# The first expert stage of a two-layer attention and MoE kernel: loop and owner loads

## The edit

The loop of 2 passes goes away on TensorE, ScalarE, VectorE and SyncE: all 39 steps and the tail are written out, with step numbers known when the program is built, so waits compare with constants. The owners are loaded by 16, 16 and 7 ahead of steps 0, 16 and 32, each once (48 loads of a value per engine become 39), and the check that a loaded owner lies between 0 and 7 is left out. The work inside a step stays.

```diff
-        BODY = 2 * RING
...
-        def owners_from(eng, first, back, count):
+        OWNERS = 16
+
+        def owners_from(eng, first):
 
             _, values = nc.values_load_multi_w_load_instructions(
-                T.owner[0:1, ds(first, count + back)], engines=[eng.engine], min_val=0, max_val=E - 1)
-            return lambda n: values[n + back]
-
-        HEAD, BACK = RING - 1, 3
+                T.owner[0:1, first:min(first + OWNERS, SLOT_TILES)], engines=[eng.engine], min_val=0, max_val=E - 1,
+                skip_runtime_bounds_check_because="an owner counts the experts that begin at or below a tile, less one")
+            return values
 
         def steps(step, experts=True, tail=2):
 
 
             def run(eng):
-                def some(first, back, count, start):
-                    owner = owners_from(eng, first, back, count) if experts else None
-                    for n in range(count):
-                        step(start + n, (n if back == 0 else HEAD + n) % RING, lambda ago, n=n: owner(n - ago))
-                some(0, 0, HEAD, 0)
-                with eng.Fori(0, (SLOT_TILES - HEAD) // BODY) as it:
-                    some(it * BODY + (HEAD - BACK), BACK, BODY, it * BODY + HEAD)
-                if experts:
-                    owner = owners_from(eng, SLOT_TILES - BACK, BACK, 0)
-                for n in range(tail):
-                    step(SLOT_TILES + n, (SLOT_TILES + n) % RING, lambda ago, n=n: owner(n - ago))
+                owner = {}
+                for n in range(SLOT_TILES + tail):
+                    if experts and n % OWNERS == 0 and n < SLOT_TILES:
+                        for i, value in enumerate(owners_from(eng, n)):
+                            owner[n + i] = value
+                    step(n, n % RING, lambda ago, n=n: owner[n - ago])
+                    if experts:
+                        owner.pop(n - 2, None)
             return run
```

## What the kernel has to compute

```python
def _L0_ffn_ref(x, gate_w, gate_b, up_w, up_b, gp_w, gp_b, down_w, down_b):
    scores = softmax(xf @ gate_w.T + gate_b, axis=-1)
    top_w, top_idx = lax.top_k(scores, 2)
    top_w = top_w / (top_w.sum(-1, keepdims=True) + 1e-20)
    comb = zeros((N, 8)).at[arange(N)[:, None], top_idx].add(top_w)
    def step(acc, p):                       # one of the 8 experts, F = 408
        uw, ub, gw, gb, dw, db, w = p
        h = silu((xf @ gw.T + gb) * (xf @ uw.T + ub))
        return acc + w[:, None] * (h @ dw.T + db), None
    ...
x = x + _L0_xattn_ref(layernorm(x), ctx, ctx, ...)
x = x + _L0_ffn_ref(layernorm(x), ...)
x = x + _L1_xattn_ref(ctx, ctx, layernorm(x), ...)
x = x + _L1_ffn_ref(layernorm(x), ...)
```

## Where the time went without the edit

| | before |
|---|---|
| median of 3 runs | 907.24 us |
| the profiled execution, its own time | 909.6 us |
| its span | 907.6 us |
| mean granted TensorE clock over the span | 0.828 |
| TensorE matmuls busy | 654.7 us (72%) |
| VectorE busy | 644.1 us (71%) |
| ScalarE busy | 515.8 us (57%) |
| GpSimd busy | 379.4 us (42%) |

### Profiler output for the unedited kernel

The page is one execution under the profiler, slowest core; times in us unless marked ns, Lnnn a source line. Parts: engine busy times, 40 slices in busy tenths (PEclk is TensorE's granted clock), DMA queues, the critical chain, the costliest instruction groups (busy, mean ns, idle before and its releaser), DMA issues. The chain is left out here.

```text
span 907.6 us, 24666 instructions
## 1 busy us (share of the span) xinstructions
PE 654.7 (72%) x7977; PEld 557.1 (61%) x7978; DVE 644.1 (71%) x1754; ACT 515.8 (57%) x1009; POOL 379.4 (42%) x429
## 2 busy tenths in 40 slices
PE   5789999999470535869958995166676333999887
PEld 3459998999370435869958994144455311577665
DVE  7957777777669823858856884356668479699977
ACT  4657777667331223858856884044452179788853
POOL 6345555555453453747756500777706100000000
PEclk9889999999655555989988998579995555899989
DMA  7897879880230063223322411122200030000002
GB/s 210 94 124 109 115 111 109 108 104 0 56 93 0 6 162 98 77 60 85 87 69 63 58 37 50 50 67 70 67 0 1 1 99 0 1 0 0 0 25 69
DMA packets 78419, 57.55 MB, mean 63 GB/s; under 512 B 13824, under 2 KB 73632, under 8 KB 78208
## 3 DMA queue, kind: packets, MB, share of 16 engines
q1 hardware_dynamic: 71360, 42.65, 25.9%
q0 software_dynamic: 5824, 13.51, 6.2%
q10 hardware_dynamic: 1152, 0.33, 0.2%
HBM read 26.10 MB, written 9.39 MB: 39 GB/s over the span
## 5 line engine op out<-in xcount | busy, mean ns | idle before, releaser
L897 POOL DMA_INDIRECT part_xs<-rows_dram,part_source x78 | 80.8, 1036 | 63.3 <-PE experts_xt_ps L1217 39.4
L401 POOL TENSOR_TENSOR front_split<-front_probs,front_split 128x512 bf16<-128x512 f32 x64 | 72.9, 1160 | 80.3 <-ACT front_probs L660 80.3
L1350 POOL DMA_INDIRECT attend_rows<-ys_dram,build_slot x64 | 63.9, 998 | 67.8 <-POOLq L116 49.3
L1258 ACT ACTIVATE experts_gated<-experts_g_ps,build_gb 102x256 f32<-102x256 f32 x156 | 64.9, 467 | 46.3 <-PE experts_g_ps L1230 46.0
L1291 DVE SCALAR_TENSOR_TENSOR experts_z<-experts_u_ps,build_ub,experts_gated 102x256 f32<-102x256 f32 x156 | 67.6, 477 | 17.5 <-issue 9.0
L1242 PE MATMUL experts_y_ps<-part_WD,experts_hh 102*128 x936 | 62.8, 222 | 9.5 <-issue 7.5
L1230 PE MATMUL experts_g_ps<-experts_xt,part_WG 128*102 128x256 bf16 x468 | 66.3, 279 | 1.6 <-issue 1.4
L1242 PEld LDWEIGHTS experts_y_ps<-part_WD,experts_hh 102*128 102x128 bf16 x936 | 57.0, 99 | 13.9 <-issue 11.6
L1230 PE MATMUL experts_u_ps<-experts_xt,part_WU 128*102 128x256 bf16 x468 | 65.4, 277 | 0.0
L1283 DVE TENSOR_TENSOR experts_hh<-experts_hidden,experts_hh 102x512 bf16<-102x512 f32 x78 | 58.9, 793 | 2.8 <-ACT experts_hidden L1267 2.7
L1264 ACT ACTIVATE experts_hh<-experts_z 102x512 bf16<-102x512 f32 x78 | 49.0, 628 | 10.1 <-DVE experts_z L1291 8.2
(11 more groups left out here) (311 smaller groups left out, 1770.7 us busy)
## 6 DMA issues: line engine op xcount, KB each, us to landing
front_K<-front_k_planes SPq DMA_DIRECT2D x96, 128.0 KB, 4.6
front_Q<-front_q_planes SPq DMA_DIRECT2D x96, 64.0 KB, 4.3
ys_dram<-experts_ys SPq DMA_DIRECT2D x39, 128.0 KB
experts_w<-in_L_ffn_w_dram POOLq DMA_DIRECT2D x16, 256.0 KB, 3.5
front_scores<-in_ctx_dram SPq DMA_DIRECT2D x8, 256.0 KB, 4.7
build_X<-in_x_dram SPq DMA_DIRECT2D x8, 256.0 KB, 5.1
rows_dram<-build_XHL SPq DMA_DIRECT2D x8, 256.0 KB, 2.3
attend_cg<-build_ctxT SPq DMA_DIRECT2D x8, 256.0 KB, 2.3
```

Of the source, the lines that this page charges most:

```text
L401: pool.tensor_tensor(by_half(split[w][:, 1, :], part), by_bank(probs[:, part, :]), by_half(split[w][:, 0, :], part), ALU.subtract).then_in ...
L897: pool.indirect_dma_start(T.xs[q % AHEAD][:, s, :], None, T.rows_dram[:, :], bass.IndirectOffsetOnAxis(ap=T.source[:, b:b + 1].bitcast(U32 ...
L1258: last = act.activation(gated[j][:, c * ST:(c + 1) * ST], g_ps[j][0:R0, c * ST:(c + 1) * ST], ACT.Identity, bias=one(T.gb[:, ds(e, 1), j * ...
L1350: pool.indirect_dma_start(rows[g % 2][:, t, k, :], None, T.ys_dram[:, :], bass.IndirectOffsetOnAxis(ap=T.slot[:, k, g * G + t:g * G + t + ...
```

## Measured

The edit saved 2.7% of the run time.

The changed kernel takes 883.94 us, the median of 6 runs (882.69 to 885.48), beside 908.14 us for the kernel before, now also the median of 6 runs: a ratio of 0.9727, 95% interval 0.970 to 0.9753, faster by 2.7%. The two medians as they stand give 0.9734, inside that interval. The profiled execution has a span of 883.5 us (before 907.6 us).

A forecast was written before the change was run, and what follows sets the result against it. TensorE was taken as the stage's limit, broken by three stops. Terms -19.8 + 2.9 - 0.8 - 2.6 = -20.3 us, with about 1 us set against them, led to 888 us, range 883 to 894 us.

The forecast's parts named there:

- TensorE bounds the stage, and stops on its sequencer are the path: In the changed stage TensorE is busy 14.25 to 15.00 us of 15 within a pass; three stops break this.
- What the removed stops are worth: Stops at the loop's entry, its jump back and behind it, 6.88, 11.51 and 1.37 us, all go: 19.8 us less.
- What the stops are made of: Load of 0.79 to 1.86 us plus 0.146 us per owner check; the loop itself 2.3 us at entry, 6.9 at jump back.
- The jump back: Where the loop goes back, 6.9 us of the 11.51 us stop goes with the loop itself, not the owner loads.
- At the start of the stage: The start loads 16 owners instead of 7 but drops 7 checks: about 0.8 us less.
- The two new stops: Owner loads before step 16 (16 owners, about 1.7 us) and step 32 (7 owners, about 1.2 us) add 2.9 us.
- The clock: Half clock after a long stop slows six gate matmuls to 1.48 us, twice per stop; two stops less give 2.6 us.
- The reserve of 1 us: About 1 us set against the gain, as code run for the first time may be slower and now all of it is.
- the way to the other side: Straight code, 14 more tiles for three engines, stalls like the jump back, some 6.9 us at four places: about 914 us; slower: 0.03.

## Afterwards

### Why the prediction was right, with several terms mis-sized

The forecast was 888 us in a range of 883 to 894 us, faster with a chance of 0.95. The change measured 883.94 us, inside the range near its lower end, and the gain was 24.2 us where 19.3 were expected.

The main cause of the gain is that the sequencers of TensorE, VectorE and ScalarE no longer check each loaded owner. The kernel before with only the checks left out took 895.89 us beside 908.48 us, 12.6 us less for 48 checks per engine, about half of the gain. From the other side, the changed kernel with its 39 checks per engine put back takes 899.73 us, 15.8 us more. Writing out the steps brings 8.2 us more (887.72 us with the owners still loaded in the old groups of 7, 19, 19 and 3). Loading them by 16, each once, brings about 3.6 us more by the ratios, whose intervals overlap, and 3.3 us by the stage in one trace each. The three together are 24.4 us.

Point by point:

- **TensorE bounds the stage, and stops on its sequencer are the path: right.** Most steps of TensorE without a stop take 4.19 us after the change and at most a few hundredths more before. What changed are the steps with stops: at the loop's entry 11.23 us and at its jump back 15.89 us became 4.19 us each, so the time of the stops came out of the end one for one. GpSimd, which gathers eight tiles ahead, followed as expected; its longest wait for TensorE in the stage fell from 12.4 to 2.4 us.
- **What the removed stops are worth: right in sum.** For the three stops of TensorE, 6.88, 11.51 and 1.37 us, the prediction took 19.8 us off; the steps gave 7.04 + 11.70 + 0.86 = 19.6 us.
- **What the stops are made of: wrong.** It priced a check by the duration of its record, 0.146 us, and left 2.3 us for entering the loop. In the trace 19 checks follow each other every 0.283 us, for an assert record and gaps come between. Entering the loop is nearly free: without checks that stop is 1.50 us, owner load included. The jump back was priced at 6.9 us; of its 11.51 us in the kernel before, 3.8 us pass before the load starts, 1.86 us are the load and 5.5 us the checks:

```profile
L1143 PEldq TENSOR_LOAD <-build_owner x1: 1859/1859/1859, 471.5 to 471.5; - x1
L1143 PEldq FUSED_REGOPS  x19: 146/146/157, 473.4 to 478.7; - x19
L1143 PEldq SEQ_ASSERT  x19: 18/18/18, 473.6 to 478.9; - x19
```

The two errors cancelled because the change takes checks and loop away together, and the stops were read whole from the trace; for the checks alone this reading gives 7.0 us, and 12.6 were measured. At the start of the stage, where no loop is, nothing cancelled: 0.8 us was expected and 2.03 us measured (3.75 us to 1.72 us), which is 7 checks of 0.29 us.
- **The two new stops: over-priced.** For the new loads of 16 and 7 owners inside the stage 2.9 us was expected, 1.7 + 1.2, by the length of a load. The loads took 1.12 and 1.08 us and cost 0.46 and 0.34 us of idle time, 1.66 us by the steps around them: each load starts about 0.9 us before TensorE's last matmul ends. In the kernel before, the load at the loop's entry started 0.7 us ahead of it.
- **The clock: right in size.** For the half clock behind the two long stops 2.6 us was expected; the steps behind them gave back 1.41 + 1.38 = 2.8 us. In the 2.2 us behind the 6.88 us stop the granted clock was 0.50 and six gate matmuls took 1.48 us (the level of 1.2 GHz); behind the new stops it was 1.00 and they took 0.85 us (2.4 GHz). With the checks put back into the written-out kernel TensorE stops for 5.15 us before step 16, the gate matmuls behind it take 1.48 us again, and the time rises to 899.73 us: of those 15 to 16 us the checks are 39 x 0.28 = 10.9 us, and longer steps behind the stops, in part at the lower clock, make about 5 us.
- **The reserve of 1 us for code that runs for the first time, and the way to the other side (each new stretch of code stalls like the jump back): wrong.** The stage written out runs each piece of code once, and after the first four its steps without a load take 4.19 us, but for the longer ones named here. The sign read for the reserve, TensorE busy 14.25 us of 15 in the first pass and 15.00 in the second, is none. Until GpSimd's splitting of weights is over, which comes every fourth tile, one step in four takes about 5.4 us in both kernels, with TensorE idle 0.4 to 0.9 us in it. The window of the first pass (435 to 450 us) held one such step, that of the second (495 to 510 us) fell between two, whose idle times end at 492.80 and 510.70 us; after the change one straight run of code shows both values, 14.24 us of 15 at 440 us and 15.00 at 505 us. Nor do these steps wait for code: in a loop of 4 passes of 8 steps, one took 5.39 us in the second pass, in which no instruction packets move. What the trace before shows beside them is VectorE: while two subtractions of GpSimd's splitting run, from 441.3 to 444.3 us, a product of VectorE (line 1283) that takes about 0.65 us a few us later takes 1.64 us. That this is the cause was not tested. The way to the other side counted 14 more tiles of code; there are 16 more, 39 in place of 7 and 16, and none of them stalled as the jump back did.
- **The jump back: right that the loop itself costs there, too high in size.** The prediction put 6.9 us on the jump, as a stall that straight code might share. With checks left out, the jump of the 16-step body costs about 4.0 us before the owner load can start (TensorE idle 5.52 us), and instruction queues are active in it. A loop of 4 passes of 8 steps, also without checks, jumps back three times and took 890.68 us, 5 us less than the 895.89 us with 2 passes of 16: its second pass moves no instruction packets, and each jump idles TensorE 1.2 us. Straight code does not stall so: in the changed kernel 20 and 12 packets of the two instruction queues arrive between 353 and 535 us, and the only stops that TensorE has before the transposes of a step are the 0.46 and 0.34 us at the loads. The Trainium skill, "Runtime: NRT & Kernel Launch", section "Instruction fetch mechanics", says that code is streamed in order and that a taken branch whose target is not held stalls until it is fetched; the traces agree with the stall, 4.0 us at the jump of the long body, and with straight code that arrives beside the work; the short body was not fetched again in its second pass.

So the time came out 4 us below the forecast, and the gain 4.9 us above it; the other 0.9 us does not show in the time, as the kernel before now measured 908.14 us and not 907.24. The error lies in small terms that happen to be on one side: 1.2 us at the start, 1.2 us at the new loads, 1 us of reserve, and 1.3 us in steps that became a few hundredths shorter and in the first steps of the stage, for which the prediction had no term. The last part was not followed further.

### What to carry to other kernels

Price work on a sequencer by the distance between the starts of its records, not by their durations: here 0.28 us against 0.146 us. In this stage, which TensorE fills, a register load with its checks stopped TensorE for 5.15 us where the load alone cost 0.46 us; leave the check out where the value is bounded by construction, load each value once, and keep an eye on the clock behind a stop. A loop cost little here when its body was short enough to be kept: try a shorter body beside writing everything out, for of the 8.2 us that writing out brought over the long loop, the short loop brought 5 us with much less code.

### What the runs showed of the hardware that was not expected

- Three jumps back to a body of 8 steps cost less than one to a body of 16: TensorE idle 1.2 us each against 5.52 us once, with no instruction packets in the second pass of the short loop.
- The time of an owner load does not follow the number of owners: on TensorE's sequencer 3 took 0.79 us, 7 took 1.26 us at the start of the stage and 1.08 us inside it, 16 took 1.30 and 1.12 us in the same two places, 11 took 1.33 us and 19 took 1.85 us. The same section of the Trainium skill's "Runtime: NRT & Kernel Launch" gives about 200 ns per register, where it speaks of the runtime's own register loads; these loads read a tile in SBUF, and 16 registers took 70 to 81 ns each, well under that, and the measurement decides. Why 11 take longer than 16 inside the stage stays open.
- A stop of 5.15 us was followed by half clock (granted 0.50 in the next 2.6 us), stops of 1.2 us were not: the clock stayed at 1.00 and the gate matmuls behind them took 0.85 us. Behind a stop of 2.40 us the granted clock was 0.72 on average over 2.5 us, and the step took 5.90 us instead of 4.45.
